# Last stage of an attention and ternary feed-forward block: bias through a matmul, scaling on ScalarE, rounding on VectorE

**Trace summary.** One profiled execution on the slowest core, in us unless ns is written; L12 is line 12 of the kernel. 1 busy time (PEld: TensorE's weight loads), 2 busy tenths in 40 slices (PEclk: granted clock), 3 DMA queues, 4 the chain that ended last, 5 costly groups with the idle time before them and its releaser, 6 DMA issues.

```text
span 1851.2 us, 49369 instructions
## 1 busy us (share of the span) xinstructions
PE 1732.6 (94%) x15312; PEld 1264.8 (68%) x15312; DVE 1398.9 (76%) x4086; ACT 1186.5 (64%) x3089; POOL 616.2 (33%) x1010
## 2 busy tenths in 40 slices
PE   7999999999999999999999999999999999984666
PEld 6677777776777777776777777776777777652222
DVE  5687777777787867777787768777777777785998
ACT  4566666666666656666666656666666666753555
POOL 3232333323323323333332323333332333313554
PEclk9999999999999999999999999999999999997898
DMA  6112212121212112121212112121212121112665
GB/s 193 41 44 57 58 47 65 39 66 43 68 42 64 39 46 70 36 64 47 64 47 64 41 38 70 47 59 47 64 43 66 45 58 41 47 46 75 222 229 196
DMA packets 73248, 126.69 MB, mean 68 GB/s; under 512 B 12704, under 2 KB 12704, under 8 KB 72992
## 3 DMA queue, kind: packets, MB, share of 16 engines
q1 hardware_dynamic: 48416, 89.93, 14.6%
q0 software_dynamic: 24576, 33.59, 9.1%
HBM read 56.37 MB, written 33.55 MB: 49 GB/s over the span
## 4 chain that ended last, share of the span: by engine, by line
PE 78%; DVE 9%; issue 7%; ACT 2%; POOL 2%; DMA 1%; DVEq 0%; POOLq 0%; ACTq 0%; SPq 0%
PE bank L1032 18%; PE bank L1017 12%; PE bank L940 12%; PE bank L941 11%; PE bank L942 11%; PE bank L1049 9%; DVE probs_t L887 2%; DVE probs_t L892 2%; PE bank L1036 2%; PE bank L951 2%; DVE probs L792 2%; PE bank L1101 1%; ACT probs L603 1%; DVE q_lo L691 1%; POOL att_lo L481 1%
## 5 line engine op out<-in xcount | busy, mean ns | idle before, releaser
L603 ACT ACTIVATE probs<-probs,neg_max 128x384 f32<-128x384 f32 (+1 forms) x1024 | 609.1, 597 | 76.4 <-DVE neg_max L792 75.0
L792 DVE CUSTOM_DVE_ANT_0 probs<-bank,mask 128x384 f32<-128x384 f32 (+1 forms) x1024 | 510.9, 536 | 74.0 <-PE bank L1017 69.2
L589 ACT COPY probs_t<-bank 128x384 f32<-128x384 f32 (+1 forms) x512 | 238.3, 465 | 442.1 <-PE bank L1032 442.1
L1032 PE MATMUL bank<-ident,probs 128*128 128x128 f32 x2944 | 441.5, 284 | 10.7 <-issue 6.5
L1032 PEld LDWEIGHTS bank<-ident,probs 128*128 128x128 f32 x2944 | 314.7, 141 | 111.3 <-issue 98.5
L778 DVE COPY probs_t<-bank 128x384 f32<-128x384 f32 (+2 forms) x512 | 307.9, 601 | 42.4 <-PE bank L1032 29.8
L489 POOL COPY spread<-inv_sum 128x128 f32<-128x128 f32 x256 | 75.6, 295 | 574.7 <-DVE inv_sum L782 438.6
L1049 PE MATMUL bank<-probs_t,v 128*32 128x128 f32 x5888 | 215.2, 278 | 9.3 <-ACT probs_t L589 5.1
L1049 PEld LDWEIGHTS bank<-probs_t,v 128*32 128x32 f32 x5888 | 146.3, 110 | 97.8 <-issue 91.7
L603 ACT ACTIVATION_READ_ACCUMULATOR probs<-probs,neg_max 128x1 f32 x1024 | 192.6, 188 | 0.0
L455 POOL DMA_DIRECT2D q_stack<-q_stack x256 | 128.1, 505 | 185.6 <-DVE q_lo L691 119.9
(11 more groups left out here) (109 smaller groups left out, 2998.9 us busy)
## 6 DMA issues: line engine op xcount, KB each, us to landing
x_in<-in_L_attn_x_dram SPq DMA_DIRECT2D x16, 1024.0 KB, 5.4
x_res<-in_L_attn_x_dram SPq DMA_DIRECT2D x64, 256.0 KB, 2.7
k_stack<-k_lo POOLq DMA_DIRECT2D x256, 64.0 KB, 1.9
q_stack<-q_stack POOLq DMA_DIRECT2D x256, 64.0 KB, 1.9
out_dram<-x_res SPq DMA_DIRECT2D x64, 256.0 KB, 2.0
out_dram<-v SPq DMA_DIRECT2D x32, 512.0 KB, 3.0
x_in<-out_dram SPq DMA_DIRECT2D x16, 512.0 KB, 4.0
probs<-out_dram SPq DMA_DIRECT2D x16, 512.0 KB, 4.2
```

Source lines behind the costliest of these rows:

```text
L589: nc.scalar.copy(probs_t[:, parity, h * WIN + keys[0] * P:h * WIN + keys[1] * P], t_bank[0][:, keys[0] * P:keys[1] * P]).then_inc(out_even, 1)
L603: nc.scalar.activation(probs[:, j, cols], probs[:, j, cols], ACT.Exp, bias=neg_max[:, j:j + 1], scale=-1.0, accum_out=row_sum[:, j:j + 1]) ...
L792: nc.vector.tensor_tensor_reduce(out=probs[:, j, cols], in0=scores[h][:, cols], in1=mask[:, cols], scale=-SCALE, scalar=FAR, op0=ALU.add, ...
L1032: last = nc.tensor.transpose(t_bank[h % 2][:, j * P:(j + 1) * P], probs[:, parity * HG + h, j * P:(j + 1) * P], ident[:, :])
```

**Starting point.**

| | us |
|---|---|
| timed, median of 3 | 1848.93 |
| the profiled execution, its span | 1851.2 |
| TensorE busy in the span | 1732.6 |
| VectorE busy in the span | 1398.9 |
| VectorE busy in the 20 us from 1740, 1760, 1780 | 19.79, 20.00, 20.00 |
| TensorE busy in the same stretches | 15.06, 11.59, 11.63 |
| wait of VectorE for GpSimd's maximum over partitions (L545) | 6.3 |
| GpSimd's bias add for a pair (L537), mean of one | 2.5 |
| the factors of all rows are made at (L879) | 1696.45 |

**Computes.**

```python
# x: 4 x 2048 x 512, float32
x = x + attention(layernorm(x))          # 16 heads, window of 128 keys to either side
h = layernorm(x)
w_scale  = mean(abs(weight))             # weight: 512 x 512
q_weight = sign(weight) * (abs(weight) > 0.5 * w_scale)
i_scale  = max(abs(h)) / 127             # over the whole tensor
q_input  = clip(round(h / i_scale), -128, 127)
out = x + (q_input @ q_weight.T * w_scale * i_scale + bias)
```

**Modification.** GpSimd's `biased` and its maximum over partitions go. The maximum is written across 128 columns, transposed by TensorE and reduced by VectorE. ScalarE scales and shifts each block (`affine`, four blocks ahead of its `copy_ints`), VectorE only rounds (`round_off`, one pass, bfloat16 out, two blocks ahead of `result`). The bias, divided by the product's scale, is split into three bfloat16 rows (`bias_split`), and a matmul of ones with them opens each block's accumulation. `result` adds x from the loaded tile and writes to the tile that is stored, so a pair's slot is loaded again after `result`, and no longer after the rounding and the bias add.

```diff
@@ -276,10 +280,14 @@
         flat_probs = probs[:, :, :].rearrange("p a b -> p (a b)")[:, 0:CB * D].rearrange("p (b n) -> p b n", b=CB)
         y_in_pair = [t[:, i:i + 2, :] for t in (x_in, flat_probs) for i in range(0, CB, 2)]
         y_in = [y_in_pair[i // 2][:, i % 2, :] for i in range(YR)]
-        y_t = [probs_t[:, :, :].rearrange("p a b -> p (a b)")[:, i * D:(i + 1) * D] for i in range(4)]
-        y_base_pair = [v[:, 2 * i:2 * i + 2, :] for i in range(PAIRS)]
-        y_base = [v[:, i, :] for i in range(YR)]
+        flat_t = probs_t[:, :, :].rearrange("p a b -> p (a b)")
+        y_t = [flat_t[:, i * D:(i + 1) * D] for i in range(4)]
+        bias_part = flat_t[:, 4 * D:4 * D + D // 2].bitcast(BF16)
+        y_out_pair = [v[:, 2 * i:2 * i + 2, :] for i in range(PAIRS)]
+        y_out = [v[:, i, :] for i in range(YR)]
+        wide = att[:, 0, 0, :]
+        bias_rest = [bias_v[:, :], bias_o[:, :]]
         int_rows, int_cols = (att[:, i, :, :].rearrange("p g r -> p (g r)").bitcast(BF16).rearrange("p (i n) -> p i n", i=2)
                               for i in range(2))
...
@@ -378,19 +386,17 @@
             def store_y(p, i):
-                sp.wait_ge(y_done, p * 2 + 2)
-                sp.dma_start(out_blocks[:, bass.ds(p * 2, 2), :], y_base_pair[i]).then_inc(y_stored[i], 16)
+                sp.dma_start(out_blocks[:, bass.ds(p * 2, 2), :], y_out_pair[i]).then_inc(y_stored[i], 16)
             with sp.Fori(0, BLOCKS // YR - 1) as t:
                 for i in range(PAIRS):
-                    sp.wait_ge(y_int, t * YR + i * 2 + 2)
-                    hold(sp)
-                    sp.wait_ge(y_biased, t * PAIRS + i + 1)
+                    sp.wait_ge(y_done, t * YR + i * 2 + 2)
                     hold(sp)
                     load_y(t * PAIRS + PAIRS + i, i)
                     store_y(t * PAIRS + i, i)
             for i in range(PAIRS):
+                sp.wait_ge(y_done, BLOCKS - YR + i * 2 + 2)
                 store_y(BLOCKS // 2 - PAIRS + i, i)
             for i in range(PAIRS):
                 sp.wait_ge(y_stored[i], 16 * (BLOCKS // YR))
...
@@ -529,25 +535,7 @@
             x1_power(CHUNKS - 1, 0, CB)
-            def biased(i, t):
-                pool.wait_ge(y_loaded[i], t * 16 + 16)
-                if not isinstance(t, int):
-                    pool.wait_ge(y_stored[i], t * 16)
-                nc.gpsimd.tensor_tensor(y_base_pair[i], y_in_pair[i], bias_f[:, :].unsqueeze(1).to_broadcast([P, 2, D]),
-                                        ALU.add).then_inc(y_biased, 1)
-            pool.wait_ge(pv_done, BLOCKS * GROUPS)
-            biased(0, 0)
             x1_power(CHUNKS, 0, 1)
-            pool.wait_ge(tail, 5)
-            nc.gpsimd.partition_all_reduce(small[:, 5:6], small[:, 4:5], P, bass.bass_isa.ReduceOp.max).then_inc(tail_pool, 1)
-            for i in range(1, PAIRS):
-                biased(i, 0)
-            with pool.Fori(1, BLOCKS // YR) as t:
-                for i in range(PAIRS):
-                    biased(i, t)
         @block.scalar
...
@@ -629,28 +617,37 @@
-            def integer(b, i4):
-                act.wait_ge(y_round, b + 1)
-                act.wait_ge(y_turned, count(b - 1))
-                nc.scalar.activation(int_rows[:, i4 % 2, :], y_t[i4], ACT.Relu, bias=unround[:, :]).then_inc(y_int, 1)
+            act.wait_ge(y_scaled, 2)
+            def affine(b, i, t):
+                act.wait_ge(y_loaded[i // 2], (t + 1) * 16)
+                act.wait_ge(y_int, count(b - 3))
+                if not isinstance(b, int):
+                    hold(act)
+                nc.scalar.activation(y_t[i % 4], y_in[i], ACT.Identity, bias=y_offset[:, bass.ds(b + 1, 1)],
+                                     scale=q_scale[:, bass.ds(b + 1, 1)]).then_inc(y_affine, 1)
             def copy_ints(b, i):
                 act.wait_ge(y_turned, b + 1)
                 act.wait_ge(y_mm, count(b - 1))
-                nc.scalar.activation(int_cols[:, i, :], y_bank_t[i], ACT.Identity, bias=unshift[:, :]).then_inc(y_copied, 1)
-            integer(0, 0)
-            integer(1, 1)
-            copy_ints(0, 0)
-            integer(2, 2)
-            copy_ints(1, 1)
-            integer(3, 3)
-            with act.Fori(0, BLOCKS // 4 - 1) as t:
-                for i in range(4):
-                    copy_ints(t * 4 + i + 2, i % 2)
-                    integer(t * 4 + i + 4, i)
-            copy_ints(BLOCKS - 2, 0)
-            copy_ints(BLOCKS - 1, 1)
+                nc.scalar.copy(int_cols[:, i, :], y_bank_t[i]).then_inc(y_copied, 1)
+            for b in range(AHEAD):
+                affine(b, b, 0)
+            for b in range(YR):
+                copy_ints(b, b % 2)
+                affine(b + AHEAD, (b + AHEAD) % YR, (b + AHEAD) // YR)
+            with act.Fori(1, BLOCKS // YR - 1) as t:
+                for i in range(YR):
+                    ahead = i + AHEAD
+                    copy_ints(t * YR + i, i % 2)
+                    affine(t * YR + ahead, ahead % YR, t + ahead // YR)
+            for b in range(BLOCKS - YR, BLOCKS):
+                ahead = b + AHEAD
+                copy_ints(b, b % 2)
+                if ahead < BLOCKS:
+                    affine(ahead, ahead % YR, ahead // YR)
         @block.vector
...
@@ -869,52 +866,68 @@
             nc.vector.tensor_tensor(peak[:, 1, 1:], peak[:, 0, 1:], rstd1[:, 1:], ALU.mult).then_inc(tail, 1)
             dve.wait_ge(tail, 4)
             nc.vector.tensor_reduce(small[:, 4:5], peak[:, 1, 1:], AX_X, ALU.max).then_inc(tail, 1)
-            dve.wait_ge(tail_pool, 1)
+            dve.wait_ge(tail, 5)
+            nc.vector.tensor_copy(wide, small[:, 4:5].to_broadcast([P, P])).then_inc(peak_wide, 1)
+            dve.wait_ge(peak_turned, 1)
+            nc.vector.tensor_reduce(small[:, 5:6], t_bank[0][:, 0:P], AX_X, ALU.max).then_inc(tail, 1)
+            dve.wait_ge(tail, 6)
             nc.vector.tensor_scalar(small[:, 6:7], small[:, 5:6], 1.0 / QMAX, None, ALU.mult).then_inc(tail, 1)
-            dve.wait_ge(tail, 6)
+            dve.wait_ge(tail, 7)
             nc.vector.reciprocal(small[:, 7:8], small[:, 6:7]).then_inc(tail, 1)
-            nc.vector.tensor_tensor(small[:, 8:9], small[:, 1:2], small[:, 6:7], ALU.mult).then_inc(tail, 1)
-            dve.wait_ge(tail, 8)
-            nc.vector.tensor_scalar(q_scale[:, 1:], rstd1[:, 1:], small[:, 7:8], None, ALU.mult).then_inc(tail, 1)
+            nc.vector.tensor_scalar(small[:, 8:9], small[:, 1:2], small[:, 6:7], TINY, ALU.mult, ALU.max).then_inc(tail, 1)
             dve.wait_ge(tail, 9)
-            def shift(b, i, t):
-                dve.wait_ge(y_loaded[i // 2], (t + 1) * 16)
-                dve.wait_ge(y_int, count(b - 3))
-                nc.vector.tensor_scalar(y_t[i % 4], y_in[i], stats[:, bass.ds(b + 1, 1), 0], q_scale[:, bass.ds(b + 1, 1)],
-                                        ALU.subtract, ALU.mult).then_inc(y_shift, 1)
-            def round_up(b, i):
-                dve.wait_ge(y_shift, b + 1)
-                nc.vector.tensor_scalar(y_t[i % 4], y_t[i % 4], ROUND, ROUND + QMAX, ALU.add, ALU.min).then_inc(y_round, 1)
-            def result(b, pair, i):
+            nc.vector.tensor_scalar(q_scale[:, 1:], rstd1[:, 1:], small[:, 7:8], None, ALU.mult).then_inc(y_scaled, 1)
+            dve.wait_ge(y_scaled, 1)
+            nc.vector.scalar_tensor_tensor(out=y_offset[:, 1:], in0=stats[:, 1:, 0], scalar=-1.0, in1=q_scale[:, 1:],
+                                           op0=ALU.mult, op1=ALU.mult).then_inc(y_scaled, 1)
+            def round_off(b, i):
+                dve.wait_ge(y_affine, b + 1)
+                dve.wait_ge(y_turned, count(b - 1))
+                nc.vector.tensor_scalar(int_rows[:, i % 2, :], y_t[i % 4], ROUND, ROUND, ALU.add,
+                                        ALU.subtract).then_inc(y_int, 1)
+            def result(b, i, t):
                 dve.wait_ge(y_mm, b + 1)
-                dve.wait_ge(y_biased, pair + 1)
-                nc.vector.scalar_tensor_tensor(out=y_base[i], in0=y_bank_m[i % 2][:, :], scalar=small[:, 8:9],
-                                               in1=y_base[i], op0=ALU.mult, op1=ALU.add).then_inc(y_done, 1)
-            shift(0, 0, 0)
-            round_up(0, 0)
-            for b in range(1, AHEAD):
-                shift(b, b, 0)
-                round_up(b, b)
-            with dve.Fori(0, BLOCKS // YR - 1) as t:
+                if not (isinstance(t, int) and t == 0):
+                    dve.wait_ge(y_stored[i // 2], t * 16)
+                nc.vector.scalar_tensor_tensor(out=y_out[i], in0=y_bank_m[i % 2][:, :], scalar=small[:, 8:9],
+                                               in1=y_in[i], op0=ALU.mult, op1=ALU.add).then_inc(y_done, 1)
+            def bias_split():
+                nc.vector.reciprocal(small[:, 9:10], small[:, 8:9]).then_inc(bias_made, 1)
+                dve.wait_ge(bias_made, 1)
```

(63 more changed lines are left out.)

**Forecast.** A serial loop between VectorE and TensorE was taken to bound the last stage: first result at 1697 us, 63 laps x 3.3 = 208, about 4 for the end, 1909 us profiled, less 2.3 when timed: 1907 us, range 1880 to 1945.

**Effect.** Change in run time: +1.5%.

The kernel with the change takes 1878.24 us (median of 4 runs, 1874.87 to 1881.94), the kernel before 1849.2 us beside it: a ratio of 1.0152, 95% interval 1.0132 to 1.0171. The profiled execution has a span of 1873.9 us, 22.7 us over that of before.

What follows compares the result with a forecast made beforehand.

Steps and rivals of the forecast that it cites:

- The serial lap: Last stage: multiply(b), result(b), round(b+2), turn(b+2), multiply(b+1) become one serial loop; 63 laps x 3.3 = 208 us.
- The 2.2 us per block: Last stage of the kernel before: present time per block, below which each engine's own load was to fall.
- The size of the lap at full clock: Last stage: turn, five matmuls, result, rounding, handover and way back added to 3.15 us per lap.
- handover 0.21: Last-stage lap: passing from TensorE to VectorE, put at 0.21 us per lap.
- way back 0.1: Last-stage lap: the way back to TensorE after VectorE's rounding, put at about 0.1 us.
- The clock: Last stage: TensorE rests about 1.5 us per lap, so a mixture of clock levels was taken, lap 3.3 us.
- The start: Before the last stage: 6.3 us all-reduce wait gained, less about 1 for transpose; about 4 lost to bias split; first result 1697.
- the 6 us allowed: Start of last stage: from scales ready at 1691 us to the first result at 1697 us.
- The sum: Whole kernel: first result at 1697, 63 laps for 208 us, about 4 us of last result and store: 1909 us profiled.
- 2.3 us were then taken off: Whole kernel: step from the profile's 1909 us to a timed run, 2.3 us less, giving 1907 us.
- GpSimd's part: Last stage before: VectorE's roundings stretch from 0.41 to 1.91 us while GpSimd adds the bias; the change removes that add.
- The way to the other side: Last stage: turns and roundings run ahead, TensorE sets a 2.0 us period, about 1825 us; chance of faster 0.05.

**Why the prediction was right in direction and wrong in size.**

The main cause of the measured 1.5% is a serial lap that the program order of two engines closes. VectorE rounds block b+2 only after the result of block b, and TensorE turns block b+2 before it multiplies block b+1; so in each lap the two engines take turns, and each waits for the other (VectorE 1.57 us, TensorE 1.18). The lap is 2.66 us, against 2.30 us per block in the kernel before, where VectorE was full, and 63 times the difference is the 22.7 us between the two profiled executions. With the rounding alone put ahead of the result the same kernel took 1827.18 us instead of 1878.24, and 0.9866 of the kernel before. The step that failed is the size of the lap: 3.3 us were forecast, of which 0.50 us are pieces counted one after the other that overlap or are shorter, and 0.15 us a share of half clock that the profiled execution shows for one lap only.

- **The serial lap.** It was predicted from the order of the instructions: result, rounding, turn, product, result. Right. A copy of 0.42 us per block, added on VectorE after the rounding, where it waits for TensorE anyway, cost nothing (1875.31 us); the same copy between result and rounding cost 0.33 us per block (1901.43 us). And the results stayed 2.66 us apart when the loads were over, so the reload does not set the lap. The 2.2 us per block that were put down for the kernel before are those of its regular stretches, with results 1.45 and 2.95 us apart in turn; over the whole stage it took 2.30.
- **The size of the lap at full clock: wrong.** It was put at 3.15 us, by adding the lengths of the pieces: turn 0.39, five matmuls 1.30, handover 0.21, result 0.74, rounding 0.41, way back 0.1. The trace's starts give 0.23 + 0.22 + 1.06 + 0.67 + 0.47 = 2.65. The lengths overlap: the bias matmul starts 0.17 us before the turn's last transpose ends, the product 0.16 us before the bias matmul ends, the rounding 0.08 us before the result ends. That is 0.41 us. The handover of 0.21 us from TensorE to VectorE, read where the attention stage ends, is not there in the lap: the product's end (1755.78 + 1.03) lies 0.03 us ahead of the result's start. The way back took 0.06 us. Against that, the five matmuls' lengths came to 1.41 us (0.38 + 1.03), and turn and result to 0.01 us more each. Together the sum was 0.50 us too long per lap, 31.5 us over 63.
- **The back-to-back step of a matmul.** The Trainium skill, "TensorE: Matmul & The Clock Gate", section "Wait — 56ns, not 53.3ns?", gives 215.7 ns from start to start of matmuls of 512 columns at the higher clock. This trace agrees: 0.22 us from the bias matmul to the product, and moving that matmul out of the lap shortened it by 0.22 us (2.66 to 2.44).
- **The clock: wrong.** A mixture of levels was assumed, 0.15 us per lap, 9.5 us in all, because TensorE rests in each lap. In the profiled execution the first lap ran at 0.50 and took 3.92 us, and from about 1707 us to the end the clock was 1.00. That the worry was not idle is seen in the kernel with the bias matmul left out: its clock stayed at 0.50, its lap was 3.49 us, and it took 1926.38 us. The change ran at 1.00 in most of its laps, but the prediction had no row that could tell which level a lap like this keeps.
- **The start: wrong by the other sign.** The first result was put at 1697 us and came at 1702.28. The last attention block's sum started 1.7 us later than in the execution before (1686.82 against 1685.08), and from the last of the factors to the first result it took 8.9 us (1693.40 to 1702.28) where 6 had been allowed, as the split of the bias ran from 1695.59 to 1699.87 and the first product at half clock. Gain and loss at the start cancel: before, the first result had come at 1702.08. Of the 6 us allowed, 4 were for the split; but without any split the kernel before had taken 5.6 us from its factors to its first result (1696.45 to 1702.08).
- **The sum.** 1909 us in the profile, less 31.5 for the overlaps, less 9.5 for the clock, plus 5.3 for the start, gives 1873.3; the profile has 1873.9. To come to a timed run, 2.3 us were then taken off, which set the span of one execution before (1851.2) against the median of others (1848.93). In one and the same execution the time is longer than the span: 1875.72 us for the 1873.9. That step had its sign wrong, by 4 us, and the error made the miss smaller: 29 us in the timed medians (1907 against 1878.24), 35 us in the profile (1909 against 1873.9).
- **GpSimd's part.** Without its add the rounding takes 0.42 us on average in all 64 blocks. Before it had taken 0.90 us on average, and lengths of 0.41 and 1.91 us had alternated in the middle of the stage. The Trainium skill, "SBUF — State Buffer", section "Who interferes with whom", says that VectorE in its two-port modes and GpSimd lock each other out of a shared port for the length of an instruction. The trace of before agrees: the rounding that took 1.91 us ran from 1759.04 to 1760.95, and the add beside it from 1758.02 to 1760.67. No run takes the add away alone. The freed time went into waits: VectorE idles 1.57 us of every 2.65.
- **What the fifth matmul cost.** Inside the lap 0.22 us per block: with it issued a block earlier, in the time in which TensorE waits for the rounding, the kernel took 1860.6 us, 1.0039 of the kernel before. Even then the serial lap, 2.44 us, is longer than the 2.30 us of before. With the rounding first, leaving it out gained nothing: 1827.18 us with it and 1830.49 without.
- **The way to the other side** was named: if the roundings run ahead, a period of about 2.0 us and 1825 us. With rounding and result exchanged the lap was 1.87 us and the time 1827.18 us. But the limit is another: the reload of the tiles sets that lap (the chain passes through a load of 3.9 us once in four blocks, that is every 7.5 us) and not TensorE, so that the figures agree is luck.

**What to carry to other kernels.**

Before engine loads are added up, write the instructions of each engine in program order and look for a circle: if an engine's next input for its neighbour stands behind a wait for that neighbour's last output, the period is the sum of the circle, and taking work off other engines gives nothing. Size such a circle by the differences between starts in the trace, since the lengths of pipelined instructions overlap. And when an engine is relieved, put what others wait for (here the rounding) ahead of what nobody waits for at once (the result), and look next at what the shorter period runs into.

**What the runs showed of the hardware.**

TensorE did less and took longer: with four matmuls per lap instead of five, the granted clock stayed at 0.50 from 1690 us on, in a stage of 230 us, the product took 1.91 us instead of 1.03, and the kernel 1926.38 us instead of 1878.24. What lifts it is not settled by these runs: with the bias matmul moved a block earlier, the same instructions in the same order ran at 0.50 until about 1797 us in one execution, TensorE busy for 11 to 12 us of every 15, and at 1.00 after it, while five other executions had a mean clock of 0.986 to 0.989. Of the two levels, 1.2 and 2.4 GHz, a lap with waits in it can keep either; 3.49 and 2.44 us were measured for this same lap.
